# Count build of a two-layer graph attention kernel: per-tile columns made in bulk before the first turn, 122 build turns instead of 125

## The diff under test

The rows and columns of the count build are no longer made in every turn. Two loads bring the sources and targets of 1000 tiles before the first turn; VectorE makes the codes of all of them, TensorE transposes them in 16 pieces, and ScalarE copies them into a column store in bf16. A turn then only expands one-hots from eight of these columns. The places of the tiles and of the stores come from the first and last targets of the tiles, which were loaded already. Eight tiles are built in each of 122 turns instead of 125; the loops of the engines that take part in the build unroll the turns from 120 on. The build's slots after the last turn fall away, as does the clear of bins that no later turn fills, and the carry stands one step earlier in ScalarE's turn. The diff is cut to its core.

```diff
+NB = 122
+HALF = 4
+COL_TILES = 1000
+COL_GROUPS = 8
 BE = BT * P
 JW = 5
 HI = 50
 KN = 2 * HI
 CODE = JW * HI
 SW = 32
-AT_STARTS, AT_CARRY, AT_FLUSH = 8, 13, 14
+AT_PLACES = 5
+OFF_TILE = 255.0
+SLOTS = [1, 1, 1, 1, 1, 1, 1, 1]
...
+        bulk = parts(arena[:, 2 * SW * KN // 4:], *([COL_GROUPS * P] * 4))
+        bulk_i = [bulk[k].bitcast(I32) for k in range(2)]
...
+        tile_cols = spare[:, COL_TILES:2 * COL_TILES].bitcast(BF16).rearrange("p (k t) -> p k t", k=2)
+
+        seen = iota_wide[:, 0:2 * NB].rearrange("p (k c) -> p k c", k=2)
+
...
+        col_banks = [(psD, 0), (psZ, COL_TILES // 2), (psE, 0), (psU, COL_TILES // 2)]
...
+        def over_first(eng, turn, chain=None, per_round=0):
+
+            rounds = NB // RING
+            for r in range(RING):
+                turn(0, r)
+            with eng.Fori(1, rounds) as i:
+                if chain:
+                    chain.enter(i - 1, per_round)
+                for r in range(RING):
+                    turn(i, r)
+            if chain:
+                chain.leave(rounds - 1)
+            for c in range(rounds * RING, NCH):
+                turn(c // RING, c % RING)
+
...
-                def load_build(i, r):
-
-                    if not exists(NCH, i, r):
-                        return
-                    c, b = i * RING + r, r % 2
-                    since(sp, "b_taken", c - 1)
-                    passed()
-                    sp.dma_start(b_int[0:BT, b, 0, :], src[bass.ds(c * BE, BE)].rearrange("(t p) -> t p", p=P)).then_inc(s[f"b_in_{b}"], 16)
-                    sp.dma_start(b_int[0:BT, b, 1, :], dst_pad[bass.ds(c * BE + 1, BE)].rearrange("(t p) -> t p", p=P)).then_inc(s[f"b_in_{b}"], 16)
-                    before = c * BE if isinstance(c, int) and c == 0 else (c - 1) * BE
-                    sp.dma_start(b_first[0:1, b, 0:1], dst_pad[bass.ds(before, 1)].rearrange("(p a) -> p a", p=1)).then_inc(s[f"b_in_{b}"], 16)
-                    sp.dma_start(b_first[0:1, b, 1:2], dst_pad[bass.ds(c * BE, 1)].rearrange("(p a) -> p a", p=1)).then_inc(s[f"b_in_{b}"], 16)
-                    sp.dma_start(b_first[0:1, b, 2:2 + BT], dst_pad[bass.ds(c * BE + 1, BE)].rearrange("(t p) -> p t", p=P)[0:1, :],
-                                 allow_slow_non_contiguous=True).then_inc(s[f"b_in_{b}"], 16)
+                def load_columns():
+
+                    for k, ap in enumerate((src, dst)):
+                        sp.dma_start(bulk_i[k][0:BLOCK, :].rearrange("p (g e) -> p g e", g=COL_GROUPS),
+                                     ap[0:COL_TILES * P].rearrange("(g p e) -> p g e", p=BLOCK, e=P)).then_inc(s["cols_in"], 16)
 
...
-                        load_build(*step(i, r, 2))
...
-                    for c in range(2):
-                        load_build(0, c)
+                    load_columns()
...
-                    over(sp, NCH, turn)
-                    flush((NCH - 1) // RING, (NCH - 1) % RING)
-                    sp.wait_ge(s["flushed"], 16 * NCH)
+                    over_first(sp, turn)
+                    sp.wait_ge(s["flushed"], 16 * NB)
...
-                        if l == 0 and k == LATE + 1:
+                        if l == 0 and k == LATE:
                             carry(i, r)
...
-                    if l == 0 and exists(NCH, *step(i, r, -1)):
+                    if l == 0 and exists(NB, *step(i, r, -1)) and exists(NB, *step(i, r, 1)):
...
-                    over(act, count, turn, own, 3 * RING)
-                    look((count - 1) // RING, (count - 1) % RING)
+                    for k, (bank, at) in enumerate(col_banks):
+                        act.wait_ge(s["cols_turned"], k + 1)
+                        n = COL_TILES // 2
+                        act.activation(tile_cols[:, k // 2, at:at + n], bank[:, 0:n], ACT.Copy).then_inc(s["cols_made"], 1)
+                    over_first(act, turn, own, 3 * RING)
...
-                def turn_build(i, r):
-
-                    if not exists(NCH, i, r):
-                        return
-                    c = i * RING + r
-                    pe.wait_ge(s["b_rows"], c + 1)
-                    since(pe, "b_cols", c)
-                    passed()
-                    pe.transpose(psTab[:, BUILD:BUILD + BT], b_flt[0:BT, 0, :], ident[0:BT, 0:BT])
-                    pe.transpose(psTab[:, BUILD + BT:BUILD + 2 * BT], b_flt[0:BT, 2, :], ident[0:BT, 0:BT]).then_inc(s["b_turned"], 1)
+                def turn_columns():
+
+                    pe.wait_ge(s["cols_ready"], 1)
+                    for k, (bank, _) in enumerate(col_banks):
+                        half = COL_GROUPS // 2
+                        for g_ in range(half):
+                            at = (k % 2 * half + g_) * P
+                            last = pe.transpose(bank[:, g_ * BLOCK:(g_ + 1) * BLOCK], bulk[3 - k // 2 * 2][0:BLOCK, at:at + P], ident[0:BLOCK, 0:BLOCK])
+                        last.then_inc(s["cols_turned"], 1)
 
...
-                        if l == 0 and k == BT - 1:
-                            turn_build(*after)
...
-                    turn_build(0, 0)
+                    turn_columns()
                 if l == 0:
-                    over(pe, count, turn)
+                    over_first(pe, turn)
...
-                if l == 0:
-                    for slot in range(LATE):
-                        build(count // RING, count % RING, slot)
...
-                def rows_build(i, r):
-
-                    if not exists(NCH, i, r):
-                        return
-                    c, b = i * RING + r, r % 2
-                    dve.wait_ge(s[f"b_in_{b}"], 80 * (i * (RING // 2) + (r // 2 + 1)))
-                    since(dve, "b_turned", c)
-                    bld.start(dve.tensor_copy(b_flt[0:BT, 0:2, :], b_int[0:BT, b, :, :]))
-                    bld.link(dve.tensor_scalar(b_first[0:1, b, :], b_first[0:1, b, :], 0.0, None, ALU.max))
-                    bld.start(dve.tensor_scalar(b_flt[0:BT, 2, :], b_flt[0:BT, 1, :], b_flt[0:BT, 1, 0:1], float(HI), ALU.subtract, ALU.mult))
-                    bld.start(dve.tensor_scalar(b_off[0:BT, :], b_flt[0:BT, 1, :], head_end[0:BT, :], OFF_CODE, ALU.is_ge, ALU.mult))
-                    bld.start(dve.tensor_tensor(offs[0:1, r, AT_CARRY:AT_CARRY + 1], b_first[0:1, b, 1:2], b_first[0:1, b, 0:1], ALU.subtract))
-                    bld.start(dve.tensor_copy(offs[0:1, r, AT_FLUSH:AT_FLUSH + 1], b_first[0:1, b, 1:2]))
-                    base_, last_ = b_first[0:1, b, 1:2], (r + 1) % RING
-                    bld.start(dve.tensor_tensor(offs[0:1, r, LATE:BT], b_first[0:1, b, 2:2 + BT - LATE], base_.to_broadcast([1, BT - LATE]), ALU.subtract))
-                    bld.link(dve.tensor_tensor(offs[0:1, last_, 0:LATE], b_first[0:1, b, 2 + BT - LATE:2 + BT], base_.to_broadcast([1, LATE]), ALU.subtract))
-                    dve.sem_inc(s["b_taken"], 1)
-                    dve.tensor_tensor(b_flt[0:BT, 2, :], b_flt[0:BT, 2, :], b_off[0:BT, :], ALU.add).then_inc(s["b_rows"], 1)
-                    bld.link(dve.tensor_tensor(b_seen[0:BT, :], b_seen[0:BT, :], b_off[0:BT, :], ALU.add))
-
-                def cols_build(i, r):
-
-                    if not exists(NCH, i, r):
+                def make_columns():
+
+                    a, b, c, d = (t[0:BLOCK, :] for t in bulk)
+                    by_tile = [t.rearrange("p (g e) -> p g e", g=COL_GROUPS) for t in (b, c)]
+                    dve.wait_ge(s["cols_in"], 32)
+                    bld.start(dve.tensor_copy(a, bulk_i[0][0:BLOCK, :]))
+                    bld.link(dve.tensor_copy(b, bulk_i[1][0:BLOCK, :]))
+                    bld.link(dve.tensor_scalar(d, a, 1.0 / KN, 0.5 / KN - 0.5, ALU.mult, ALU.add))
+                    bld.link(dve.tensor_scalar(c, d, ROUND, None, ALU.add))
+                    bld.link(dve.tensor_scalar(d, c, ROUND, None, ALU.subtract))
+                    bld.link(dve.scalar_tensor_tensor(out=a, in0=d, scalar=-float(KN), in1=a, op0=ALU.mult, op1=ALU.add))
+                    bld.link(dve.tensor_scalar(c, a, HI - 0.5, None, ALU.is_ge))
+                    bld.start(dve.scalar_tensor_tensor(out=d, in0=c, scalar=float(BLOCK), in1=d, op0=ALU.mult, op1=ALU.add))
+                    bld.link(dve.scalar_tensor_tensor(out=a, in0=c, scalar=-float(HI), in1=a, op0=ALU.mult, op1=ALU.add))
+                    bld.link(dve.tensor_tensor(by_tile[1], by_tile[0],
+                                               by_tile[0][:, :, 0:1].to_broadcast([BLOCK, COL_GROUPS, P]), ALU.subtract))
+                    bld.link(dve.scalar_tensor_tensor(out=a, in0=c, scalar=float(HI), in1=a, op0=ALU.mult, op1=ALU.add))
+                    bld.link(dve.tensor_scalar(c, b, head_end[0:BLOCK, :], OFF_TILE, ALU.is_ge, ALU.mult))
+                    bld.start(dve.tensor_reduce(masked[0:BLOCK, 2:3], c, AX, ALU.add))
+                    bld.link(dve.tensor_tensor(b, a, c, ALU.max))
+                    dve.sem_inc(s["cols_ready"], 1)
+
+                def make_places():
+
+                    n = NB - 1
```

(150 more changed lines are left out.)

13 lines of the change are left out of this document (4 added, 9 removed).

## The computation

```python
def _gat_conv(x, src, dst, W, a_src, a_dst, b, n_nodes):
    h = x @ W.T
    alpha_s = h @ a_src
    alpha_d = h @ a_dst
    e = _leaky(alpha_s[src] + alpha_d[dst], NEG_SLOPE_ATT)
    m = jax.ops.segment_max(e, dst, num_segments=n_nodes)
    ex = jnp.exp(e - m[dst])
    z = jax.ops.segment_sum(ex, dst, num_segments=n_nodes)
    alpha = ex / z[dst]
    msg = h[src] * alpha[:, None]
    out = jax.ops.segment_sum(msg, dst, num_segments=n_nodes) + b
    return out

x0 = jnp.maximum(_layernorm(x), 0.0)       # 12500 x 96
h = _leaky(_graph_norm(_gat_conv(x0, src + loops, dst + loops, W1, ...)), 0.01)
h = _graph_norm(_gat_conv(h, src + loops, dst + loops, W2, ...))
out = x + _leaky(h + x0, 0.01)
```

## The kernel as it stood

| | before |
|---|---|
| median of three runs | 7233.9 us (7233.77 to 7237.39) |
| profiled execution, its own time | 7233.11 us |
| span of the profiled execution | 7231.1 us |
| POOL (GpSimd) busy | 5036.3 us, 70% |
| PE (TensorE) busy | 4827.4 us, 67% |
| DVE (VectorE) busy | 4588.6 us, 63% |
| ACT (ScalarE) busy | 3649.9 us, 50% |
| chain that ended last | POOL 69%, issue 23%, PE 4%, DMA 2% |

### One profiled run, no edit

How to read it: one execution, slowest core, us unless ns; L and a number is a source line. 1 busy time by engine, 2 the same in 40 slices (tenths; PEclk the granted TensorE clock), 3 DMA queues, 4 the chain that set the end, 5 groups by cost and what they waited for, 6 DMA issues and landing times.

```text
span 7231.1 us, 129429 instructions
## 1 busy us (share of the span) xinstructions
PE 4827.4 (67%) x28090; PEld 3649.9 (50%) x28090; DVE 4588.6 (63%) x13753; ACT 3649.9 (50%) x9870; POOL 5036.3 (70%) x5319
## 2 busy tenths in 40 slices
PE   4677777777777777777777665665666665656655
PEld 3455555555555555555555434444444544445442
DVE  4677777777777777777777543565565565555645
ACT  2444444444444444444444444665666556556544
POOL 1777777777777777777777417777777777777750
PEclk8555555555555555555555555575575675665765
DMA  4222222222222222222222232222222222232223
GB/s 121 52 57 56 54 56 56 56 55 55 56 56 56 54 56 56 56 54 56 56 56 55 47 84 61 50 63 63 53 61 62 59 59 59 63 70 49 62 43 103
DMA packets 371096, 433.11 MB, mean 60 GB/s; under 512 B 202648, under 2 KB 269098, under 8 KB 369523
## 3 DMA queue, kind: packets, MB, share of 16 engines
q0 software_dynamic: 169600, 268.99, 18.7%
q1 hardware_dynamic: 197705, 153.87, 7.8%
q10 hardware_dynamic: 3250, 4.80, 0.2%
HBM read 350.77 MB, written 77.53 MB: 59 GB/s over the span
## 4 chain that ended last, share of the span: by engine, by line
POOL 69%; issue 23%; PE 4%; DMA 2%; SPq 1%; DVE 1%; POOLq 0%; ACT 0%; DVEq 0%; ACTq 0%
POOL big L684 69%; PE bank L1252 1%; PE bank L1020 1%; DMA y_d<-room 1%; DMA room<-y_d 0%; PE bank L1085 0%; DMA out_dram<-room 0%; PE bank L1253 0%; SPq L416 0%; PE bank L1249 0%; PE bank L1264 0%; SPq L427 0%; DMA t_int<-dst_pad 0%; DMA table<-zeros 0%; DMA room<-in_x_dram 0%
## 5 line engine op out<-in xcount | busy, mean ns | idle before, releaser
L684 POOL DMA_INDIRECT big<-table,c_idx x5300 | 5020.8, 947 | 1974.0 <-issue 1614.8
L773 ACT ACTIVATE side<-bank 64x512 bf16<-64x512 f32 (+1 forms) x1484 | 798.7, 538 | 2080.3 <-PE bank L1050 1995.2
L1085 PE MATMUL bank<-room,big 128*98 128x64 f32 x10600 | 1824.8, 352 | 5.5 <-ACT big L761 5.0
L1085 PEld LDWEIGHTS bank<-room,big 128*98 128x98 f32 x10600 | 1740.2, 266 | 18.9 <-ACT big L761 5.1
L761 ACT ACTIVATE big<-big,c_w 128x97 f32<-128x97 f32 x5300 | 1515.2, 366 | 0.1
L1050 PE MATMUL bank<-ident,room 128*64 128x128 f32 x5300 | 1350.8, 400 | 129.9 <-ACT side L773 77.4
L1112 PE MATMUL bank<-arena 128*125 128x250 bf16 x2000 | 658.8, 433 | 482.4 <-DVE arena L1443 348.7
L1050 PEld LDWEIGHTS bank<-ident,room 128*64 128x64 f32 x5300 | 774.9, 164 | 329.3 <-issue 168.2
L1171 PE MATMUL bank<-ident,c_v 128*25 128x128 f32 x212 | 86.9, 410 | 1180.6 <-DVE c_v L1550 1180.6
L1443 DVE TENSOR_TENSOR arena<-bank,arena 125x500 f32 x1000 | 678.7, 679 | 212.6 <-DVE arena L1443 75.7
L1171 PEld LDWEIGHTS bank<-ident,c_v 128*25 128x25 f32 x212 | 24.9, 117 | 1200.6 <-DVE c_v L1550 1150.4
(11 more groups left out here) (248 smaller groups left out, 6047.0 us busy)
## 6 DMA issues: line engine op xcount, KB each, us to landing
big<-table,c_idx POOLq DMA_INDIRECT x5300
counts_d<-arena SPq DMA_DIRECT2D x125, 390.6 KB
big<-table SPq DMA_DIRECT2D x125, 193.4 KB
a_win<-table SPq DMA_DIRECT2D x1060, 0.5 KB
arena<-counts_d SPq DMA_DIRECT2D x5, 3125.0 KB
room<-y_d SPq DMA_DIRECT2D x75, 187.5 KB, 2.4
t_int<-dst_pad SPq DMA_DIRECT2D x636, 12.5 KB
table<-room SPq DMA_DIRECT2D x50, 193.4 KB
```

The source lines that it names most:

```text
L684: pool.indirect_dma_start(rows[:, r, t, :], None, table, bass.IndirectOffsetOnAxis(ap=c_idx[:, r, t:t + 1], axis=0)).then_inc(ring["gather ...
L773: act.activation(onehot_t[0:W, k % TURN_BUFS, 0:n * P], psX[0:W, 0:n * P], ACT.Copy).then_inc(s["onehot_copied"], 1)
L1085: last = pe.matmul(bank_sum[PAIR[r]][0:SUMS, k * W:(k + 1) * W], rows[:, r, t, 0:SUMS], onehot[:, r, t, :], start=(t % GT == 0), stop=(t % ...
```

## On the chip

About level: a run takes 0.28% less time than it did.

The kernel takes 7213.87 us (median of seven runs, 7210.8 to 7221.24), against 7234.01 us for the kernel before, timed beside it: 20.1 us less. The ratio is 0.9972, with a 95% interval of 0.9960 to 0.9983, so the gain is clear of zero, though not of 0.2%.

The account below looks back on a forecast made before the run. GpSimd was taken to set the time in both layers. About 16 us saved at layer one's end, with the start nearly hidden, gave 7233.9 - 16 to 17, near 7217 us; range 7209 to 7227 us.

Parts of the forecast that it names:

- GpSimd's gathers set the time of the turns: Layer one's steady stretch: gathers run back to back, nothing but issue between them, 1.254 us each, 31.3 us a turn of 25.
- the 11.9 us gap in front of TensorE's last sums: End of layer one: wait between TensorE's sums of the chunk before and its last sums, forecast to go, 11.9 us.
- 4 to 5 us of builds and one-hots ahead of it: End of layer one, same turn: builds and one-hots before TensorE's wait also go, an estimated 4 to 5 us.
- The columns at the start are hidden: Start of layer one: 13 us of VectorE and 16 transposes, nearly all hidden, as GpSimd has indices for 62.6 us of gathers.
- 122 turns of lighter work are worth nothing: Layer one's turns: five loads, two transposes and some twenty VectorE instructions removed from each run beside the gathers, so gain nothing.
- The strongest way to the other side: Start: bulk loads and columns delay first turns, gathers stop some 20 us, time about 7238 us; slower was given 0.06.

## Looking back

### Why the prediction was nearly right, and where it was not

The main cause of the 20.1 us is the end of layer one: with the build finished three turns early, the stretch from the last gather to the load of the weight sums fell from 44.7 to 28.2 us. The kernel before with the build cut to 122 turns and nothing else took 7220.0 us in place of 7235.6; the changed kernel with the build spread over 125 turns again took 7232.7.

- *GpSimd's gathers set the time of the turns.* Right. Before and after, in all 3600 us between 400 and 4000 us, nothing but issue stands between two gathers. VectorE lost 314 us of work in that stretch (2576.3 to 2262.5 us) and layer one's gathers moved by no more than the 5 us of the last point below.
- *At the end, the 11.9 us gap in front of TensorE's last sums goes, and 4 to 5 us of builds and one-hots ahead of it.* Right: the issue wait inside the gap was build work, as VectorE added six sums to the bins from 4102.01 to 4107.19 us and ScalarE's count followed at 4107.28; the gap is now 0.4 us, and the stretch from the last gather's landing to the end of the sums before it fell from 16.8 to 12.1 us, by 4.7. Together with 0.3 us behind the last sums that is the 16.5 us; about 16 was forecast.
- *The columns at the start are hidden.* Right but for 2 us. They took VectorE 13.6 us (13 was forecast, from no row) and moved its first turn from 197.6 to 208.7 us, 11.0 us later; 5.1 of these are the late start of the profiled execution. The indices of the third chunk were there at 213.0, and GpSimd came to that chunk at 234.6, so it didn't wait. But the first 50 gathers took 2.1 us more than their usual 944 ns each, against 0.2 us before: six of them started while a column instruction ran, and the longest took 1.66 us.
- *122 turns of lighter work are worth nothing.* This step failed. The prediction put the lighter turns at nothing because their work ran beside the gathers and no gather waited for it. Yet the gathers of layer one took 5.0 us less in all, 7 us less in the turns after the 2 us lost at the start. A gather is not independent of what VectorE does beside it: the row preparation's instructions, which read and write SBUF only, lengthened the gathers that ran beside them: 275 of the 3125 gathers before, 973 ns in the mean against 946 for the others, 7.9 us above 944 ns in all, close to those 7 us. Four added instructions a turn with all operands in SBUF cost 54 to 56 us, with tensor_scalar as with tensor_tensor; four with one input in PSUM cost the gathers nothing, nor did the five removed loads put back alone. Putting the row preparation back alone was not tried.

So 16.5 and 5.0 us make 21.5, where the timed runs show 20.1. The difference lies within the scatter of the seven runs, which is 10.4 us. The forecast of 7217 us was 3 us too high, and the range held, because the missed term was small here. It need not have been: 3 us of such instructions a turn moved the time by 55 us.

The strongest way to the other side, a GpSimd that runs out of indices at the start, did not happen. The bulk loads did hold up the first window loads (VectorE waited 9.8 to 10.1 us for them in all six kernels that have them, 6.8 and 6.9 us in the two that don't), but with some 20 us to spare.

### What to carry to other kernels

Where one engine runs without a gap through hundreds of turns, work removed beside it is worth only what it disturbs; look instead at what still stands behind that engine's last instruction, where side work costs its full length. Side work that can end some turns early should: three turns without it were worth 15.6 us here, and the bulk columns are not what made that possible, since the kernel before gained it as well. And before calling side work on VectorE free, lay GpSimd's instructions beside it in the timeline: if they lengthen, see whether the instruction beside them can take an input from PSUM; for the tensor_tensor instructions here that took the cost away.

### What the runs showed of the hardware

An indirect gather issued by GpSimd takes 944 ns undisturbed, and up to 1.66 us beside VectorE instructions of 125 partitions whose operands all lie in SBUF. Some 3 us of such instructions a turn cost 0.44 to 0.46 us of gathering. Even instructions on 8 partitions did it (1.05 us). One-hots of 128x1000 elements that read one input from PSUM, 1.19 us each and four a turn, left the gathers beside them at 0.94 us.

What matters is when the gather starts and what runs then. The trace after the change shows it where the columns are made, all in SBUF (timelines of GpSimd and VectorE):

```profile
199.62 1.66 POOL L692 DMA_INDIRECT big<-table,c_idx  x1 [0.30 <-issue]
201.58 0.94 POOL L692 DMA_INDIRECT big<-table,c_idx  x1 [0.30 <-issue]
...
205.32 0.94 POOL L692 DMA_INDIRECT big<-table,c_idx  x1 [0.30 <-issue]
206.57 1.52 POOL L692 DMA_INDIRECT big<-table,c_idx  x1 [0.30 <-issue]
```

```profile
199.23 1.23 DVE L1385 SCALAR_TENSOR_TENSOR arena<-arena 125x1024 f32<-125x1024 f32 x1
...
201.62 1.23 DVE L1387 TENSOR_TENSOR arena<-arena 125x1024 f32<-125x1024 f32 x1
...
204.93 1.22 DVE L1391 TENSOR_REDUCE masked<-arena 125x1 f32<-125x1024 f32 x1
206.07 1.22 DVE L1392 TENSOR_TENSOR arena<-arena 125x1024 f32<-125x1024 f32 x1
```

The gathers of 199.62 and 206.57 started while an instruction with two SBUF inputs ran, and ended 0.8 us after it. The gather of 201.58 started 0.04 us before such an instruction, ran beside it to its own end and lost nothing. The added tensor_tensor instructions show the same in numbers: 240 gathers of layer one started while one ran and took 1.17 us in the mean, and 124 that only overlapped one took 0.94 us. With the added tensor_scalar instructions it is not the start alone: 116 gathers that only overlapped one took 1.08 us. The gather of 205.32 started in a reduction with one SBUF input, with 0.83 us of it left, and lost nothing; so it was in all six kernels that make the columns in bulk (940 to 944 ns). That all operands lie in SBUF is therefore not enough to lengthen a gather.

The Trainium skill, GPSIMD Engine Reference, section Key points, says that GpSimd shares its SBUF interfaces with VectorE and contends with VectorE instructions in a 2-port mode or with two SBUF inputs. The traces agree as far as they go: tensor_tensor with two SBUF inputs and f32 tensor_scalar from SBUF both lengthened gathers (964 and 965 ns in the mean against 946), and tensor_tensor with one input in PSUM (946 ns) and the reduction with one SBUF input didn't. Which mode the tensor_scalar instructions and the reduction ran in no trace here tells.
